# Transfers within SBUF take over key tiles 2, 4 and 6 of the softmax's partial sums in blocks 8 to 14

**Profiler page.** The page is one execution under the profiler, slowest core; times in us unless marked ns, Lnnn a source line. Parts: engine busy times, 40 slices in busy tenths (PEclk is TensorE's granted clock), DMA queues, the critical chain, the costliest instruction groups (busy, mean ns, idle before and its releaser), DMA issues.

```text
span 815.0 us, 12726 instructions
## 1 busy us (share of the span) xinstructions
PE 772.4 (95%) x4284; PEld 512.2 (63%) x4284; DVE 550.9 (68%) x1121; ACT 406.9 (50%) x606; POOL 587.8 (72%) x362
## 2 busy tenths in 40 slices
PE   6877889999999999998999999999999999999996
PEld 5544545656556565654998989856556666666543
DVE  5889985766657676755787878767666676766303
ACT  3451445555555555654344434455555655555561
POOL 2470258999999999994455454569879898797980
PEclk9896999999999999999999999999999999999998
DMA  9930000111111111114687777622302121000120
GB/s 253 186 109 2 1 1 28 38 44 47 54 35 48 37 45 43 46 36 123 182 221 211 213 218 212 167 37 40 57 11 42 27 41 28 15 15 2 41 66 27
DMA packets 62968, 62.12 MB, mean 76 GB/s; under 512 B 10551, under 2 KB 47287, under 8 KB 62871
## 3 DMA queue, kind: packets, MB, share of 16 engines
q1 hardware_dynamic: 48504, 43.54, 21.5%
q0 software_dynamic: 5696, 13.58, 6.6%
q10 hardware_dynamic: 8704, 4.20, 1.8%
HBM read 41.89 MB, written 18.88 MB: 75 GB/s over the span
## 4 chain that ended last, share of the span: by engine, by line
PE 56%; POOL 28%; issue 7%; DVE 4%; ACT 2%; DMA 2%; SPq 0%; POOLq 0%; DVEq 0%; ACTq 0%
POOL psum L483 20%; PE ps L1204 8%; PE ps L1164 8%; PE ps L1178 8%; PE ps L1255 7%; PE ps L1165 7%; POOL x_sorted L499 7%; PE ps L1245 7%; PE ps L1124 3%; DVE mcol L985 2%; ACT probs L649 2%; PE ps L1056 1%; PE ps L1088 1%; PE ps L1236 1%; PE ps L1264 1%
## 5 line engine op out<-in xcount | busy, mean ns | idle before, releaser
L989 DVE TENSOR_REDUCE mcol<-ps 128x1 f32<-128x512 f32 x468 | 301.5, 686 | 164.1 <-PE ps L1204 163.4
L649 ACT ACTIVATE probs<-ps 128x1024 f32<-128x1024 f32 x256 | 258.7, 1027 | 237.9 <-PE ps L1165 221.4
L483 POOL TENSOR_TENSOR psum<-psum,probs 128x1024 f32<-128x1024 f32 x134 | 318.6, 2439 | 17.4 <-DVE slot_of L830 16.5
L1164 PE MATMUL ps<-q_hh,k_lh 128*128 128x512 f32 x512 | 209.3, 409 | 1.1 <-ACT probs L649 1.1
L1165 PE MATMUL ps<-q_l,k_h 67*128 67x512 f32 x512 | 204.3, 399 | 0.0
L1204 PE MATMUL ps<-k_lh,q_hh 128*128 128x512 f32 x512 | 177.2, 426 | 14.5 <-DVE mcol L985 6.2
L1204 PEld LDWEIGHTS ps<-k_lh,q_hh 128*128 128x128 f32 x512 | 93.4, 195 | 94.2 <-issue 68.5
L508 POOL DMA_INDIRECT y_of_tokens<-y_out,dst_of x78 | 75.3, 965 | 80.0 <-DVE y_out L927 68.1
L483 POOL TENSOR_TENSOR psum<-probs 128x1024 f32<-128x1024 f32 x32 | 77.9, 2446 | 66.8 <-ACT probs L649 35.8
L1164 PEld LDWEIGHTS ps<-q_hh,k_lh 128*128 128x128 f32 x512 | 98.0, 191 | 43.8 <-issue 14.7
L1178 PE MATMUL ps<-probs,ckv 128*32 128x512 f32 x1024 | 123.5, 598 | 1.6 <-ACT probs L649 1.6
(11 more groups left out here) (144 smaller groups left out, 601.4 us busy)
## 6 DMA issues: line engine op xcount, KB each, us to landing
w_t<-w SPq DMA_DIRECT2D x39, 258.5 KB, 2.8
w_t<-w SPq DMA_DIRECT2D x39, 256.0 KB
x_sorted<-zero_row SPq DMA_DIRECT2D x1, 5070.0 KB, 33.2
xg<-x_sorted SPq DMA_DIRECT2D x39, 130.0 KB
stage<-x_normalised ACTq DMA_DIRECT2D x32, 128.0 KB, 2.2
acc<-y_of_tokens POOLq DMA_DIRECT2D x8, 512.0 KB, 5.9
packed_w<-reciprocals SPq DMA_DIRECT2D x15, 256.0 KB
acc<-x SPq DMA_DIRECT2D x4, 512.0 KB, 6.9
```

Source lines behind the costliest of these rows:

```text
L483: pool.tensor_tensor(psum[:, pair, :], before, probs[:, u % PROBS, :], ALU.add).then_inc(pool_added, 1)
L649: act.activation(probs[:, u % PROBS, :], sc[u % 2], ACT.Exp, scale=SCALE).then_inc(probs_ready, 1)
L989: dve.reduce_max(into[:, c:c + 1], mx[:, c * QC:(c + 1) * QC], AX.X).then_inc(max_done, 1)
L1164: pe.matmul(sc[u % 2][:, here], k_lh[:, at:at + P], q_hh[:, q, :], start=True, stop=False)
```

**Starting point.**

- median of 3: 816.19 us (815.84 to 816.51)
- profiled execution, own time: 816.76 us
- its span: 815.0 us
- TensorE, matmuls, busy: 772.4 us (95%)
- GpSimd busy: 587.8 us (72%)
- VectorE busy: 550.9 us (68%)
- ScalarE busy: 406.9 us (50%)
- mean granted clock: 0.979
- GpSimd's adds, L483: 134 of 2439 ns and 32 of 2446 ns
- TensorE's sums, L1124, share of the chain that ended last: 3%

**Computes.**

```python
scores = jnp.einsum('bhsd,bhtd->bhst', q, k) * scale      # 4 x 8 heads, 1024 x 1024
attn = jax.nn.softmax(scores, axis=-1)                    # exp(s - max) / sum over the keys
o = jnp.einsum('bhst,bhtd->bhsd', attn, v_c)
x = x + attention(layernorm(x)) + experts(layernorm(x))
```

**Modification.** In blocks 8 to 14 the exponentials of key tiles 2, 4 and 6 are added to the partial sums by accumulating transfers from SBUF to SBUF, which GpSimd issues, six of 512 KB in a block. GpSimd adds the others, tile 7 too (8 adds), so that TensorE's product with ones is left with the partial sums alone. Each addition of a pair of heads waits for the one before it on the same sums: an add for a transfer's landing, a transfer for the add. From block 8 on the partial sums lie in `two_sums`, which has places for two blocks, so that a block's first add waits for the sums of the block before last. The sums of blocks 8 to 14 are made in slot 6 of the next block instead of slot 3, and the queue of SyncE moves the bias ahead of the sums. `is_put_off` is false for every unit. Two semaphores count the transfers, one for each pair.

```diff
--- before.py
+++ after.py
@@ -81,6 +81,8 @@
            10: ("max", b + 1, 0), 11: ("query", b + 2, 1), 13: ("out", b - 2, 0), 15: ("query", b + 2, 2)}.get(s)
     if u == 3:
         use = ("counts", 0, 0)
+    if s in (3, 6) and shared(b - 1):
+        use = ("sums", b - 1, 0) if s == 6 else None
     if u == UNITS - 1:
         use = ("out", NBLOCKS - 2, 0)
     if u == EXPERTS_AT + 3:
@@ -107,15 +109,41 @@
 
     if b in (EXPERTS_AT // BLOCK - 1, NBLOCKS - 1):
         return ADDED - 2
-    return ADDED if b < EXPERTS_AT // BLOCK else ADDED + 1
+    return ADDED if b < EXPERTS_AT // BLOCK else KT
+
+
+def shared(b):
+
+    return EXPERTS_AT // BLOCK <= b < NBLOCKS - 1
+
+
+def is_moved(u):
+    return shared(u // BLOCK) and u % BLOCK // 2 in (2, 4, 6)
 
 
 def is_added(u):
-    return 1 <= u % BLOCK // 2 < added(u // BLOCK)
-
-
-
-ADDS = [sum(is_added(v) for v in range(u + 1)) for u in range(UNITS)]
+    return 1 <= u % BLOCK // 2 < added(u // BLOCK) and not is_moved(u)
+
+
+def is_put_off(u):
+
+    return False
+
+
+def add_order():
+    units = []
+    for u in range(UNITS):
+        if is_added(u) and not is_put_off(u):
+            units.append(u)
+        if u % BLOCK == 3 and is_put_off(u - 4):
+            units += [u - 5, u - 4]
+    return units
+
+
+
+ADDS = {u: n + 1 for n, u in enumerate(add_order())}
+BLOCK_ADDS = [max(n for u, n in ADDS.items() if u // BLOCK == b) for b in range(NBLOCKS)]
+MOVES = [sum(is_moved(v) for v in range(u % 2, u + 1, 2)) for u in range(UNITS)]
 
 
 FETCH_AT = {EXPERTS_AT + 2: (2, 0), EXPERTS_AT + 6: (3, 0), EXPERTS_AT + 14: (2, 1), EXPERTS_AT + 18: (3, 1),
@@ -135,6 +163,9 @@
 
         def sem(name):
             return ctx.enter_context(nc.semaphore(name))
+
+        def sums_place(b, pair):
+            return two_sums[:, b % 2 * 2 + pair, :] if b >= EXPERTS_AT // BLOCK else psum[:, pair, :]
 
         acc = sb("acc", [P, NT, D])
         w2_t = sb("w2_t", [P, 3, W2_ROW])
@@ -197,6 +228,9 @@
             pass
 
         with nc.sbuf_tensor("w1_hl", [P, 2, 2, F], FP32R) as w1_hl:
+            pass
+
+        with nc.sbuf_tensor("two_sums", [P, 4, 2 * QC], FP32) as two_sums:
             pass
         psum = sb("psum", [P, 2, 2 * QC])
         w1_t = sb("w1_t", [P, 2, F])
@@ -287,6 +321,7 @@
         context_added = sem("context_added")
         context_copied = sem("context_copied")
         pool_added = sem("pool_added")
+        probs_moved = [sem(f"probs_moved{i}") for i in range(2)]
         sums_ready = sem("sums_ready")
         sums_loaded = sem("sums_loaded")
         recips_made = sem("recips_made")
@@ -391,10 +426,12 @@
                 sp.dma_start(scale, recip_dram[b].unsqueeze(1).to_broadcast([GROUP, DC, QC])).then_inc(recips_loaded, 16)
 
             def in_block(b):
-                if b > 0:
+                if b > 0 and not shared(b - 1):
                     move_sums(b - 1)
                 if b + 1 < NBLOCKS:
                     move_bias(b + 1)
+                if shared(b - 1):
+                    move_sums(b - 1)
                 if b > 0:
                     spread_recips(b - 1)
                 if b + 1 < NBLOCKS:
@@ -472,15 +509,28 @@
             def add_probs(u):
 
                 pool.wait_ge(probs_ready, u + 1)
-                kt, pair = u % BLOCK // 2, u % 2
+                b, kt, pair = u // BLOCK, u % BLOCK // 2, u % 2
+                place = sums_place(b, pair)
                 if kt == 1:
-                    if u >= BLOCK:
-                        pool.wait_ge(sums_ready, u // BLOCK)
+                    if b > EXPERTS_AT // BLOCK:
+                        pool.wait_ge(sums_ready, b - 1)
+                    elif b > 0:
+                        pool.wait_ge(sums_ready, b)
                     before = probs[:, (u - 2) % PROBS, :]
                 else:
-                    pool.wait_ge(pool_added, ADDS[u - 2])
-                    before = psum[:, pair, :]
-                pool.tensor_tensor(psum[:, pair, :], before, probs[:, u % PROBS, :], ALU.add).then_inc(pool_added, 1)
+                    if is_moved(u - 2):
+                        pool.wait_ge(probs_moved[pair], MOVES[u - 2] * 16)
+                    else:
+                        pool.wait_ge(pool_added, ADDS[u - 2])
+                    before = place
+                pool.tensor_tensor(place, before, probs[:, u % PROBS, :], ALU.add).then_inc(pool_added, 1)
+
+            def move_probs(u):
+
+                pool.wait_ge(probs_ready, u + 1)
+                pool.wait_ge(pool_added, ADDS[u - 2])
+                pool.dma_start(sums_place(u // BLOCK, u % 2), probs[:, u % PROBS, :], accum_op=ALU.add)\
+                    .then_inc(probs_moved[u % 2], 16)
 
             def scale_context(b):
                 pool.wait_ge(context_copied, b + 1)
@@ -527,8 +577,13 @@
                     send_tiles()
                 if u == ROUTED_BY:
                     pool.wait_ge(routed, 1)
-                if is_added(u):
+                if is_added(u) and not is_put_off(u):
                     add_probs(u)
+                if is_moved(u):
+                    move_probs(u)
+                if u % BLOCK == 3 and is_put_off(u - 4):
+                    add_probs(u - 5)
+                    add_probs(u - 4)
                 if u >= BLOCK and u % BLOCK == 14:
                     scale_context(u // BLOCK - 1)
                 if u in SEND_AT:
@@ -642,7 +697,9 @@
                 if u >= PROBS:
                     old = u - PROBS
                     act.wait_ge(context_added, old // 2 + 1)
-                    if old % BLOCK // 2 < added(old // BLOCK):
+                    if is_moved(old):
+                        act.wait_ge(probs_moved[old % 2], MOVES[old] * 16)
+                    elif old % BLOCK // 2 < added(old // BLOCK):
                         act.wait_ge(pool_added, ADDS[max(old, old // BLOCK * BLOCK + 2 + old % 2)])
                     else:
                         act.wait_ge(sums_ready, old // BLOCK + 1)
@@ -1107,7 +1164,7 @@
 
             def add_sums(b):
 
-                pe.wait_ge(pool_added, ADDS[(b + 1) * BLOCK - 1])
+                pe.wait_ge(pool_added, BLOCK_ADDS[b])
                 pe.wait_ge(probs_ready, (b + 1) * BLOCK)
                 for kt in range(added(b) - 1, KT):
                     last = sums_of(b, kt, aux, kt == added(b) - 1, kt == KT - 1)
@@ -1119,7 +1176,7 @@
 
                 for h in range(GROUP):
                     pair, here = h // 2, slice(h % 2 * QC, (h % 2 + 1) * QC)
-                    part = psum[:, pair, here] if kt < added(b) else \
+                    part = sums_place(b, pair)[:, here] if kt < added(b) else \
                         probs[:, (b * BLOCK + kt * 2 + pair) % PROBS, here]
                     last = pe.matmul(place[h * DC:(h + 1) * DC, 0:QC], C["ones"][:, 0:DC], part, start=start, stop=stop)
                 return last
@@ -1184,7 +1241,7 @@
                             pe.wait_ge(max_done, NC * UNITS)
                         last = sums_of(b, kt, mx, kt == added(b), False)
                 if u == UNITS - 1:
-                    pe.wait_ge(pool_added, ADDS[UNITS - 1])
+                    pe.wait_ge(pool_added, BLOCK_ADDS[NBLOCKS - 1])
                     sums_of(b, 0, mx, False, True).then_inc(sums_ready, 1)
 
             def maxima(m):
```

**Effect.** The kernel now needs 3.3% more time.

The changed kernel takes 845.16 us, median of 4 (841.78 to 847.22), against 816.35 us for the kernel before, measured beside it: a ratio of 1.0334, 95% interval 1.0297 to 1.0372. The profiled execution took 843.24 us, its span is 841.4 us, 26.4 us more than before; the mean granted clock is 0.966.

What follows compares the result with a forecast made beforehand. The prediction took GpSimd's chain of adds and landings, 39.5 us a block against TensorE's 34.1, as the bound in blocks 8 to 14: 816.2 - 6.5 + 28 = 838 us, 8 times in 10 between 814 and 856.

Steps and rivals of the forecast that it cites:

- GpSimd's busy time: In blocks 8 to 14 GpSimd's work falls to 26.6 us instead of 31, but busy time is not what counts.
- TensorE's gain: In blocks 8 to 14 TensorE drops half its sums on ones: 0.93 us a block, 6.5 us over seven blocks.
- The chain's length: GpSimd's block of eight adds, three landings and a scaling takes 38.8 us, with some 0.7 more 39.5 us.
- The landing of 5.9 us: Each 512 KB accumulating transfer in GpSimd's chain lands 5.9 us after its issue, never under 5.7.
- the rival forecast: Transfers reading SBUF land in about 4 us, chain 34 us, nothing stalls, kernel 810 us; chance of faster 0.17.
- The lag and the slack: GpSimd falls 43 us behind over blocks 8 to 14; buffers and slot 6 forgive some 15, leaving 28.
- The wait where it binds: The 28 us of lag not forgiven by exponentials' buffers and slot 6 stall ScalarE and with it TensorE.
- the sum: For the whole kernel, 816.2 us less TensorE's 6.5 plus 28 of stall gives 838 us.

**Why the prediction was right, and what it had wrong.**

The forecast was 838 us, slower, from the length of the chain; measured were 845.2 us. The direction and the main cause hold. The size holds too, but in part by luck: the lag of the chain and the slack were both put too high, by about as much.

**The cause.** In blocks 8 to 14 the partial sums are a chain of add and landing that GpSimd walks through in order, 38.7 us a block, while TensorE's work is 34.4 us. With the transfers replaced by adds on GpSimd that make its block nearly as long (38.1 us), and no transfer on the sums at all, the kernel took 840.3 us against 816.9 (ratio 1.0273, interval 1.0248 to 1.0298), most of the changed kernel's 1.0334. With those tiles left out and nothing in their place it took 810.6 us. With the transfers kept but sent into sums of their own, so that no add waits for a landing, it took 833.8 us, 20.2 us less than the chain with its sums in the same slot 3 (854.0). GpSimd's busy time fell by 29.7 us and would have misled, as the forecast said: what counts is its adds' 76.3 us of waits for landings.

**TensorE's gain.** Forecast at 0.93 us a block, 6.5 us in all. Without the transfers the block was 34.40 us instead of 35.00 and the kernel 5.1 us faster, so the term was 1.4 us too high. Making the sums in slot 6 takes a part of it: that move alone, with the old sums, made blocks of 35.6 us and cost 0.5% (0.2 to 0.8). Why TensorE is slower in that order stays open.

**The chain's length.** Forecast 39.5 us, from 8 adds of 2.47 us, three landings of 5.9 us and a scaling; the first adds of the blocks are 38.7 us apart. The adds took 2.4 us. The landing of 5.9 us was taken from a transfer that reads DRAM. Within SBUF the first transfer of a pair landed after 4.7 us in the median (4.3 to 8.5), the second after 6.8 us (6.1 to 12.4). So the rival forecast, that within SBUF a landing takes about 4 us, was nearer than 5.9 us for the first of a pair with nothing beside it, but not for the second, and the chain came to 38.7 us and not to the 34 us that it gave. The three blocks without fetches of the experts' rows between the adds took 35.6 to 38.1 us, the four with such fetches 38.6 to 42.9 us.

**The lag and the slack.** Forecast were 43 us that GpSimd falls behind over blocks 8 to 14, of which buffers and the later slot forgive 15, so that 28 count. From its first add of block 8 to the end of its last of block 14 GpSimd took 270.6 us in the changed kernel and 235.1 us with the tiles left out: a lag of 35.5 us. The slack was 5.8 us, the time by which, with the tiles left out, the last add of block 14 ends before the sums that need it. Their difference, 1.3 us by which block 8's first add came later in that execution, and 0.1 us between the last add and its reader make the 31.1 us by which block 14's sums came later (807.2 us against 776.1). Behind them the kernel took 34.2 us instead of 31.4, at a granted clock of 0.81 instead of 0.93. These two make up the 33.9 us between the spans. A lag forecast 7.5 us too large and a slack 9 us too large cancelled; that is luck.

**The wait where it binds.** Forecast was a stall of ScalarE, when the eight buffers of exponentials run out. This step was wrong. ScalarE waited 15.8 us for transfers, but TensorE waited for ScalarE only 2.0 us from 530 us on (1.5 in the kernel before). TensorE itself stands in slot 6, four times, 10.0 us in all, for GpSimd's last add. Making the sums in slot 3 instead, with the transfers and their chain kept, lengthened this wait to 14.9 us and the one for the maxima to 13.5 us, and gave 854.0 us.

**What the sum left out.** Two things. The first is that the large transfers delay the small ones: the last of the maxima's 2 KB transfers landed up to 8.6 us after its issue, and TensorE waited 8.1 us for them at four starts of blocks; in the kernel before it never waited for them. With the chain broken, the transfers going to sums of their own and no add waiting for one, the traffic alone cost 18 us (833.8 us against 815.7). The second is the clock. TensorE was busy 779.4 us in the changed kernel and 767.4 us in the one with the tiles left out, for the same 4228 matmuls: 12.0 us more, because after a gap some run for a while at the lower level (16 products in 3.58 us instead of 1.92). Together with the two kinds of gaps, 18.1 us, that is 30 of the 33.9 us between the two spans. This says where TensorE lost the time, not what set it.

The Trainium skill's page "TensorE: Matmul & The Clock Gate", section "What's actually happening", gives the array two clocks, 1.2 and 2.4 GHz. The trace agrees: granted 1.00 in full blocks and 0.76, a mix of the two, from 642 to 646 us, where a gap ended at 642.6 us and 16 products behind it took 1.9 times as long.

**Why the costs don't add.** The chain alone costs 30 us over the kernel without it (840.3 against 810.6), the traffic alone 18 us over the kernel before, both together 35 us (845.2 against 810.6). These weren't all timed on one chip; by the ratios to the kernel before, timed beside each, they are 3.4%, 2.3% and 4.0%. In the changed kernel the chain is what ends last, and TensorE's waits for the maxima fall into time in which TensorE would otherwise have waited for the chain: while it stands GpSimd walks on. From its first add of block 8 to its last of block 14 GpSimd waits for landings only, but for two waits in block 10, 8.7 us, that the profile puts down to ScalarE; there the landings (639.8 and 644.8 us) and ScalarE's results come within 0.03 us of each other. So in this execution the traffic costs time only where it makes landings late. The chain of adds that stood for it took 266.4 us, 4.2 us less than the 270.6, and its kernel 4.9 us less, which leaves little for TensorE's waits for the maxima. This is why the forecast came near although it left out the traffic and the clock: neither the stalls at the starts of blocks nor the slower products in blocks 8 to 14 lengthened the chain.

**What to carry to other kernels.**

Work moved from an engine to transfers inside one running sum doesn't run beside the engine; it becomes a chain of landings. Count the chain (issue, landing, add) against the block of the pacing engine, not the busy time, and read the slack from the trace as the time between the last add and its reader; a second accumulator takes the landings out of the chain. And look at what small transfers share the DMA engines with the large ones: the rows needed at a block's start were in time in the kernel before, where TensorE started 7.4 us after their last issue (626.0 and 633.4 us), and came up to 4 us late with 512 KB transfers in flight.

**What the runs showed of the hardware.**

Issued in pairs by GpSimd, 512 KB accumulating transfers within SBUF landed after 4.7 us (the first of a pair) and 6.8 us (the second) in the median, 4.3 us at the quickest and 12.4 us at the slowest; one that reads DRAM took 5.9 us in the kernel before. Beside such transfers an 8 KB transfer landed after 3.6 us instead of 1.4 (medians), and the last of four 2 KB ones after 3.7 to 8.6 us in the changed kernel where TensorE waited for it, against 2.7 to 5.7 us in the kernel before. Gaps of TensorE of 4.1 and 3.8 us lengthened their blocks by 6.6 and 6.1 us.
